# Second group of score maxima issued between the third and the fourth score block of cross-attention

**Profile.** One profiled execution on the slowest core, in us unless ns is written; L12 is line 12 of the kernel. 1 busy time (PEld: TensorE's weight loads), 2 busy tenths in 40 slices (PEclk: granted clock), 3 DMA queues, 4 the chain that ended last, 5 costly groups with the idle time before them and its releaser, 6 DMA issues.

```text
span 482.4 us, 8745 instructions
## 1 busy us (share of the span) xinstructions
PE 384.4 (80%) x2953; PEld 214.8 (45%) x2973; DVE 318.6 (66%) x438; ACT 232.2 (48%) x415; POOL 32.5 (7%) x100
## 2 busy tenths in 40 slices
PE   3872934788888888888888887799428999999996
PEld 1650411222222222222222221199417888888886
DVE  7440459889989888989988892001578666564753
ACT  1301350487777778777777878700112223322321
POOL 8500000000000000000000000000000000000000
PEclk9655965599999999999999999965566999999999
DMA  7895010000000000000000002000000011111101
GB/s 257 275 383 215 17 44 11 24 4 22 7 4 25 1 26 4 25 5 5 24 1 4 4 5 74 19 0 1 0 1 0 2 50 40 45 45 45 45 1 43
DMA packets 23135, 21.73 MB, mean 45 GB/s; under 512 B 5848, under 2 KB 20104, under 8 KB 22968
## 3 DMA queue, kind: packets, MB, share of 16 engines
q1 hardware_dynamic: 20768, 18.33, 12.3%
q10 hardware_dynamic: 2184, 2.26, 1.4%
q0 software_dynamic: 144, 0.64, 0.3%
HBM read 17.60 MB, written 3.52 MB: 44 GB/s over the span
## 4 chain that ended last, share of the span: by engine, by line
PE 65%; ACT 12%; DVE 8%; DMA 6%; issue 5%; ACTq 2%; SPq 1%; DVEq 0%
PE PS L850 17%; PE PS L1005 14%; PE PS L806 11%; ACT ctx_all L644 11%; PE PS L1016 9%; PE PS L960 5%; PE PS L830 4%; DMA k_buf<-k_scr 3%; DMA k_scr<-o_sb 2%; DVE tmp_b L1162 2%; SPq L307 1%; DMA wv_sb<-in_wvT 1%; PE PS L720 1%; PE PS L695 1%; PE PS L729 1%
## 5 line engine op out<-in xcount | busy, mean ns | idle before, releaser
L1162 DVE TENSOR_REDUCE tmp_b<-PS 128x1024 f32 x160 | 188.3, 1220 | 23.7 <-PE PS L830 21.4
L644 ACT ACTIVATE ctx_all<-PS 128x512 f32<-128x512 f32 x320 | 166.8, 602 | 45.2 <-PE PS L806 45.1
L806 PE MATMUL PS<-q_st,k_buf 52*128 52x512 bf16 x320 | 93.2, 392 | 33.7 <-ACT ctx_all L644 33.4
L850 PE MATMUL PS<-ctx_all,v_all 128*9 128x512 f32 x640 | 84.5, 600 | 4.4 <-issue 3.5
L830 PE MATMUL PS<-k_buf,q_st 52*128 52x256 bf16 x640 | 76.8, 289 | 13.3 <-DVE tmp_b L1162 8.8
L806 PEld LDWEIGHTS PS<-q_st,k_buf 52*128 52x128 bf16 x320 | 22.8, 94 | 135.2 <-ACT ctx_all L644 113.4
L1005 PE MATMUL PS<-xn_parts,w_parts 128*128 128x512 f32 (+1 forms) x288 | 71.6, 405 | 1.1 <-DVE w_parts L1234 1.1
L680 ACT ACTIVATE v_all<-PS 128x512 f32<-128x512 f32 (+1 forms) x48 | 28.6, 597 | 70.1 <-PE PS L1005 70.1
L1005 PEld LDWEIGHTS PS<-xn_parts,w_parts 128*128 128x128 f32 (+1 forms) x288 | 52.1, 185 | 15.5 <-issue 1.2
L1284 DVE TENSOR_TENSOR v_all<-v_all,PS 128x512 f32<-128x512 f32 (+1 forms) x48 | 32.5, 685 | 26.7 <-ACT v_all L680 26.6
L830 PEld LDWEIGHTS PS<-k_buf,q_st 52*128 52x128 bf16 x640 | 31.6, 96 | 31.9 <-DVE tmp_b L1162 14.6
(11 more groups left out here) (151 smaller groups left out, 221.7 us busy)
## 6 DMA issues: line engine op xcount, KB each, us to landing
k_buf<-in_mask SPq DMA_DIRECT2D x6, 1024.0 KB, 9.3
ctx_all<-in_ctxT SPq DMA_DIRECT2D x1, 2816.0 KB, 14.7
w_gu<-in_gu SPq DMA_DIRECT2D x8, 352.0 KB, 3.0
k_buf<-k_scr SPq DMA_DIRECT2D x12, 102.0 KB
w_dn<-in_dn SPq DMA_DIRECT2D x8, 128.0 KB, 2.8
k_scr<-o_sb ACTq DMA_DIRECT2D x1, 768.0 KB, 8.0
k_scr<-w_gu POOLq DMA_DIRECT2D x1, 624.0 KB, 8.0
x_sb<-in_x SPq DMA_DIRECT2D x1, 512.0 KB, 4.6
```

The costliest lines, as they stand in the source:

```text
L644: nc.scalar.activation(prob[:, group, k, :], PS[:, banks[k], :], ACT.Exp).then_inc(exp_done, 1)
L806: last = nc.tensor.matmul(PS[:, banks[k], :], keys, q_st[rows_of(h), s, c * 512:(c + 1) * 512], start=True, stop=not masked)
L850: last = nc.tensor.matmul(PS[32 * g:32 * g + HW + 1, OB, :], values, prob[:, RING[u][n][1], 2 * b + h, :], start=False, stop=True, skip_gr ...
L1162: nc.vector.tensor_reduce(max_all[:, bass.ds(it, 1), :] .rearrange("p n (h t) -> p (n h) t", h=2)[:, :, 2 * g:2 * g + 2], PS[:, bank:bank ...
```

**Old kernel.**

| | before |
|---|---|
| median of 3 runs | 489.56 us (482.59 to 493.21) |
| the profiled execution's own time | 484.18 us |
| its span in the profile | 482.4 us |
| mean granted TensorE clock | 0.876 |
| busy share PE / DVE / ACT / POOL | 80% / 66% / 48% / 7% |
| chain that ended last, PE / ACT / DVE / DMA | 65% / 12% / 8% / 6% |

**Task.**

```python
q = jnp.einsum('bsd,hwd->bhsw', query, Wq) + bq[:, None, :]
k = jnp.einsum('btd,hwd->bhtw', key, Wk) + bk[:, None, :]
v = jnp.einsum('btd,hwd->bhtw', value, Wv) + bv[:, None, :]
logits = jnp.einsum('bhsw,bhtw->bhst', q, k)
logits = jnp.where(mask, MASK_FILL, logits)
score = jax.nn.softmax(logits, axis=-1)
attn = jnp.einsum('bhst,bhtw->bhsw', score, v) / jnp.sqrt(jnp.float32(HW))
out = jnp.einsum('bhsw,ohw->bso', attn, Wo) + bo
...
x = x + cross_attention(layernorm(x), ctx, ctx, mask, ...)
x = x + mixture_of_experts(layernorm(x), ...)
```

**Patch.**

`scores` takes a list of heads, so that one score of a pair can be issued alone; its waits for the key copy and the mask belong to the first head. In `usual_path` the order of TensorE's instructions in a block goes from "scores 1, 2; maxima 1; scores 3, 4; maxima 2; weighted values" to "scores 1, 2; maxima 1; score 3; maxima 2; score 4; weighted values". Nothing else is changed: the same instructions, operands and waits.

```diff
-            def scores(u, n, it, e, b, masked):
+            def scores(u, n, it, e, b, masked, heads=(0, 1)):
...
-                if not isinstance(it, int):
+                if not isinstance(it, int) and 0 in heads:
                     pe.wait_ge(k_copied, nblk * u + it + (1 + MINB * (NU - 1 - u)))
-                if masked and b == 0:
+                if masked and b == 0 and 0 in heads:
                     pe.wait_ge(mask_exp, e * 2 + 2)
-                for h in range(2):
+                for h in heads:
...
-                    for b in range(2):
-                        scores(u, n, exp_block(n), at + EB, b, False)
-                        if ahead < len(units):
-                            max_scores(*units[ahead], b, False)
+                    at_e = at + EB
+                    scores(u, n, exp_block(n), at_e, 0, False)
+                    if ahead < len(units):
+                        max_scores(*units[ahead], 0, False)
+                    scores(u, n, exp_block(n), at_e, 1, False, (0,))
+                    if ahead < len(units):
+                        max_scores(*units[ahead], 1, False)
+                    scores(u, n, exp_block(n), at_e, 1, False, (1,))
                     if n == 1:
                         clear_output(u)
```

**Estimate beforehand.** The prediction took the per-block loop, with its wait on the first exponential, to bound the kernel. 72 blocks x 0.2 us = 14.4 us off 489.56 gave 475 us, 8 times in 10 between 466 and 485.

**Outcome.** Change in run time: -3.2%.

| | before | after |
|---|---|---|
| median of 4 runs each | 488.91 us | 469.56 us (467.41 to 472.12) |
| ratio, 95% interval | | 0.9676 [0.9623, 0.9729] |
| the profiled execution's own time, span | 484.18, 482.4 us | 472.12, 470.4 us |
| first scores to last weighted values, in the trace | 87.28 to 313.08: 225.8 us | 90.56 to 301.16: 210.6 us |
| mean granted TensorE clock | 0.876 | 0.872 |

The kernel is faster by 3.2%, which on 488.91 us is 15.8 us (13.2 to 18.4). The medians, taken over all runs, lie 19.4 us apart; the ratio is taken over undisturbed runs alone, and the runs of before spread from 482.59 to 493.21 us. Between the two profiled executions the attention stretch is shorter by 15.2 us and the span by 12.0 us: the attention began 3.3 us later in the profiled run after (90.56 against 87.28), in a part that is the same in both kernels.

A forecast was written before the change was run, and what follows sets the result against it.

The forecast's parts named there:

- The loop: Per key block, TensorE, ScalarE and VectorE go round one 2.59 us loop; the binding wait is on the first exponential.
- 0.14 to 0.45 us a block leave the loop, 0.2 taken: Between fourth score and weighted values, 0.53 us before: moving the second maxima saves this much; 0.2 us was used.
- VectorE's cap of 0.24 us: VectorE's two reductions, 2.35 us of a 2.59 us block, are the next floor and limit the gain per block.
- the sum: Of 80 blocks 72 carry maxima: 72 x 0.2 = 14.4 us off 489.56 us.
- The other side: Second maxima wait for VectorE's banks, delaying the fourth score; time stays about 488 us; chance of within 2%: 0.26.
- VectorE's wait of 0.23 us a block: VectorE's handover waiting beside its two reductions in each block before the change, feared to come back in every block.
- 475 us: Predicted time of the whole changed kernel, 8 times in 10 between 466 and 485; chance 0.70 for faster by over 2%.

**Why the prediction was right.**

The main cause of the gain: the four matmuls of the second maxima stood between the fourth score and the weighted values, on a loop of TensorE and ScalarE that set the time of every attention block with maxima. Put ahead of the fourth score, they run while that score waits for ScalarE's first exponential to free its bank. From the fourth score to the weighted values it is 0.31 us instead of 0.53, a block lasts 2.37 us instead of 2.59, a unit of five blocks (one of them longer than the rest) 12.90 us on average instead of 13.96, and the kernel went to 0.9676 of its time [0.9623, 0.9729], 469.56 us.

The steps of the prediction in turn:

- **The loop (first scores, first exponential, fourth score, second maxima, weighted values, next scores) binds the block, and no engine is full.** Right. With VectorE's reductions halved and the old order, the kernel took 487.62 us against 487.36, with blocks of 2.59 us: the busiest engine, VectorE, did not set the pace. With the second maxima issued twice in the old order a block grew to 2.81 us and the kernel to 501.38 us: four more matmuls behind the fourth score cost the 0.22 us that taking four away gave back.
- **0.14 to 0.45 us a block leave the loop, 0.2 taken.** It was 0.22. The choice of 0.2 went by the next step, VectorE's cap of 0.24 us, which is not what bound; that it came so near is in part luck. The number could have been read from the trace of before instead of bracketed: its last eight blocks have no maxima and already ran at 2.37 us. With 0.22 us the sum is 72 x 0.22 = 15.8 us instead of 14.4.
- **VectorE's two reductions, 2.35 us a block, cap the gain at 0.24 us.** They lay just under the new pace and set it in no more than one block in ten: with the reductions halved in the new order too, the kernel took 469.97 us, 0.9656 [0.9617, 0.9694] of the kernel before, and no block less than 2.37 us. The floor reached is that of the loop without the maxima; that the two floors lie 0.02 us apart follows from no step of the prediction.
- **The other side: the second maxima wait for VectorE to return their banks and hold up the fourth score, and VectorE's wait of 0.23 us a block, and with it the old time, comes back.** The wait is there, 0.30 to 0.37 us before the weight loads of the second maxima in three blocks of five, but in nine blocks of ten it does not outlast the first exponential. In the tenth, the fourth block of every second unit, it is 0.49 us, the fourth score starts 1.16 us after the first instead of 1.08, and the block lasts 2.44 to 2.45 us. All told this costs 0.04 us a unit (12.90 against 12.86 with VectorE's work halved). With the second maxima issued twice in the new order it begins to count: 0.30 us a unit, 472.00 us.
- **475 us.** 5.4 us above the median that came, inside the range. Between the two profiled runs the attention stretch lost 15.2 us, 0.8 more than the sum of 14.4. Of the rest, 2.2 us are the start of the sum: it was taken from 489.56 us, the median of three runs between 482.59 and 493.21, where 15 later runs of the same kernel had 487.36. What is left, 2.4 us, is within the spread of the runs after (467.41 to 472.12 us); no run assigns it to a step.

**What to carry to other kernels.**

Look for the instruction that waits on the engine that the loop goes through (here the fourth score on TensorE, 0.26 us) and ask what stands behind it without needing what it waits for. Such independent work, put ahead of the wait, was free here as far as it fitted in and its own buffers were back: one group of maxima gave back 0.22 us a block, and a second copy of it cost 0.30 us a unit of five blocks there, against 1.09 us behind the wait. The busiest engine need not be the limit: here VectorE was busy for 90% of the stretch, and halving its reductions gave nothing (487.62 us against 487.36). A stage of the same kernel that lacks the moved work (here the last blocks, 2.37 us) tells beforehand what the move can give.

**What the runs showed of the hardware.**

- Issued a second time behind the fourth score, four matmuls of 256 columns add 0.22 us to a block (2.81 us instead of 2.59), although each has a record of 0.29 us on average: the records overlap. In a block of the kernel after, the two heads of a pair, which read different halves of the partitions, start 4 ns apart (208.088 and 208.092), and the next pair 0.12 us later (208.207). At 0.22 us for four, one costs about 0.055 us (0.22 / 4). The Trainium skill, TensorEngine Tiling (Array Packing), "Key Properties", says that tiles of the array on different partitions execute matmuls in parallel; this trace agrees, with the 4 ns between the two starts of a pair. Sizing the moved work by summed records would have given 4 x 0.29 = 1.16 us, five times too much.
- Halving VectorE's reduction from 1,024 to 512 elements a partition took its record from 1.22 to 0.69 us, not to 0.61: an estimate from these two is about 1.04 ns an element and 0.16 us that stays.
- The pace of the units after alternates between 12.86 and 12.94 us and is an even 12.86 to 12.87 with VectorE's reductions halved: so the alternation comes from the waits for VectorE, whose 2.35 us a block lies just under the loop's 2.37. The 0.08 us fall on one block, the fourth of every second unit, in which the weight loads of the second maxima wait 0.49 us instead of 0.41. Why it is every second unit, no run shows.
